# A linear-attention kernel on eight cores: the key stage moved to the front, the folded weights made behind its tiles 3 to 6

## The chip, the cores and the metric

The kernel runs on 8 cores of one Trainium2 chip (two dies of four cores). Each core takes one of 8 batch entries and runs the same program on it. The time is that of the slowest core, in device microseconds. The engines are called as in the profile: PE (TensorE, matrix products), PEld (its weight loads), DVE (VectorE), ACT (ScalarE), POOL (GpSimd), SP (SyncE, which issues most transfers).

## The reference

Per batch entry, x has 2048 tokens of 512 values:

```
q = softmax(x Wq) over features      k = softmax(x Wk) over tokens      v = x Wv
ctx = (k^T v) * scale                y = (q ctx) / 512
x1  = layernorm(x + y Wo + bo)
w   = int4-quantised kernel
out = layernorm(x1 + x1 w + bias + (x1 a) b)
```

## The kernel before

**Arithmetic.** The output of k^T v is followed by Wo, so the kernel folds Wv and Wo into one matrix and needs x^T exp(k) in place of k^T v. Nearly every fp32 product is made of "pieces": a high piece, rounded to fp32r by ScalarE (`activation` with copy), and a low piece, the rest, by VectorE (`low`, line 639). One product of 128 x 512 over a depth of 512 is then 12 matmuls: four chunks `c` times high x high, high x low, low x high (`product`, lines 865 to 873). A plain fp32 matmul shows as two instructions in the profile.

**Tiles.** The tokens are 16 tiles of 128 (TILES). Weights of 512 rows are 4 chunks of 128 (CH).

**The order** of all work is written out by hand in `walk` (lines 67 to 249): each engine passes through the same list of steps and runs those that it has a function for. The engines meet through semaphores; the waits stand in the steps. Each engine runs its own instructions in order.

**The start, before the change.** SP issues in this order: four blocks of WvTo (512 KB each: 128 rows of Wv transposed and of Wo), Wk (1024 KB, one transfer, one semaphore), x^T of tile 0, of tile 1, of tiles 2 and 3, of tiles 4 to 7, Wq, x^T of tiles 8 to 11, a, b, the FFN kernel, x^T of tiles 12 to 15, bo (lines 369 to 392). Then, tile by tile, it loads the plain x rows into the place of the x^T that has been split (step K of SP, line 394). PE makes two warm-up products on zeros (`warm`, line 878; WARM = 2), then the fold: block 0 as four plain fp32 products as soon as it is loaded (line 890), blocks 1 to 3 from pieces, 12 products each (lines 892 to 898), into the four banks SUMS. ACT and DVE make the pieces of blocks 1 to 3 (steps VO), then of the four chunks of Wk (steps WK), then of x tiles 0, 1, 2 (steps X).

**The key stage.** For each tile t: the split of tile t+3 (X), the product of tile t with Wk on PE (step K, 12 products into one of two PROJ banks), its store by ACT into `keys` and the running maximum by DVE. Between them lie small steps: the split of the folded weights (VO_split, behind tiles 0 to 3), of Wq (WQ, tiles 4 to 7; the low pieces by POOL), the quantisation of the FFN kernel (quantise, tiles 8 to 11), a_split, b_split. The raw weights lie in `keys`: Wk in its tiles 0 to 3, the blocks of WvTo in tiles 4 to 11, Wq in 12 to 15; the pieces of WvTo lie in `xp` at the tiles 8 to 15, so that the split of x tile 8 waits until the fold is done.

**After it** come the query projection of 16 tiles (Q), x^T exp(k) (G), the product with the folded weights (M), and then attention output, layer norms and FFN tile by tile (A, Y, N1, U, F, Z, N2). None of that is touched.

Of the kernel before, what the change touches and what calls it, by code (L numbers as in the profile page):

```python
# [18 lines left out]
P = 128  # L19
# [29 lines left out]
WARM = 2  # L49
# [7 lines left out]
LATE_TURNED_AT = {7: 11, 8: 12, 9: 13, 10: 14, 11: 15}  # L57

# [8 lines left out]
def walk(do):  # L67
# [184 lines left out]
def build(nc, x, xT, Wq, Wk, WvTo, bo, kernel, a6, b6, out):  # L252
# [4 lines left out]
    with ctx:  # L257
# [3 lines left out]
        def sem(name):  # L261
# [83 lines left out]
        wk_loaded, wq_loaded, ffn_loaded, ab_loaded, bo_loaded = (  # L345
            sem(f"{n}_loaded") for n in ("wk", "wq", "ffn", "ab", "bo"))
# [21 lines left out]
        def _(sp):  # L368
            def setup():
# [20 lines left out]
                xt(5)  # L390
# [113 lines left out]
        def _(act):  # L504
            copy, identity, exp = ACT.Copy, ACT.Identity, ACT.Exp

            def VO(m):
                if m == 0:
                    return
# [4 lines left out]
            def WK(c):  # L514
                act.wait_ge(wk_loaded, 16)
                nc.scalar.activation(wk[:, HI, c, :], wk32[:, c, :], copy).then_inc(S["wk_high"], 1)

            def X(t):
                act.wait_ge(xt_loaded[load_of(t)], 16)
                if t == TILES - 2 * CH:  # L520

                    act.wait_ge(S["vo_psum"], CH - 1)
                nc.scalar.activation(xp[:, t, HI, :], rows[:, t, :], copy).then_inc(S["xt_high"], 1)

            def K(t):
                act.wait_ge(S["k_psum"], t + 1)
                if t >= TILES - CH:

                    act.wait_ge(S["wq_high"], CH)
                    act.wait_ge(S["wq_low"], CH)  # L530
                nc.scalar.activation(keys[:, t, :], PROJ[t % 2][:, :], copy).then_inc(S["k_stored"], 1)  # L531

            def VO_split(c):
                act.wait_ge(S["vo_psum"], CH - 1)
# [94 lines left out]
            walk({"VO": VO, "WK": WK, "X": X, "K": K, "VO_split": VO_split, "a_split": a_split, "b_split": b_split,  # L629
# [4 lines left out]
        def _(dve):  # L634
# [14 lines left out]
            def VO(m):  # L649
                if m == 0:  # L650
                    return
# [403 lines left out]
```

## Time and profile before

| | |
|---|---|
| Median of 3 runs | 278.95 us (278.75 to 279.87) |
| The profiled execution: its own time | 279.81 us |
| Its span, first to last instruction of the slowest core (core 6) | 277.5 us |
| Spans of the eight cores | 274.7 to 277.5 us |
| PE, DVE, ACT, POOL busy | 97%, 65%, 44%, 30% of the span |
| Mean granted clock of TensorE | 0.882 to 0.889 of full on the eight cores |

The span is that of one execution, which was among the longer ones. A busy PE means that a matmul was in it; the time of one matmul depends on the clock, of which the profile gives the granted part for each stretch. The duration of a single matmul in a row includes its way through the array; the distance from one start to the next is what it costs in a stream.

### The profile page before, as it was taken

The numbers are of one execution on the slowest core, as the hardware profiler recorded it, in microseconds if no ns is written. First come the engines' busy times: TensorE is split into PE (matmuls) and PEld (weight loads), VectorE is DVE, ScalarE is ACT, GpSimd is POOL, SyncE is SP. The second block draws the span as 40 slices with busy tenths as digits, with TensorE's granted clock in tenths as the row PEclk, the third lists the DMA queues.
The fourth block names the chain that finished last, engine by engine and source line by source line (L and its number), as shares of the span: only waits on it lengthen the run. The fifth ranks groups of instructions, "written<-read, shape, count | busy, mean of one in ns | idle before, by whom it ended". The sixth has DMA issues, their size and how long they took to land.

```text
span 277.5 us, 3417 instructions; the slowest of 8 cores (274.7 to 277.5 us)
## 1 busy us (share of the span) xinstructions
PE 268.8 (97%) x1097; PEld 219.1 (79%) x1097; DVE 179.4 (65%) x336; ACT 122.0 (44%) x217; POOL 83.3 (30%) x146
## 2 busy tenths in 40 slices
PE   6999999999999999999999999999999999999991
PEld 2588888888888888888888888888888888887781
DVE  0554667694347687456744645776778878888784
ACT  1463555342374466535642412254333536355622
POOL 1000024000033133213220000113565587667942
PEclk9988888888888888888888888999999999999997
DMA  7999995221003223212121020255636645553533
GB/s 173 256 341 311 302 311 179 75 77 39 2 0 95 58 76 125 64 41 76 38 75 39 2 77 0 76 168 164 200 124 182 178 146 163 160 173 129 190 115 114
DMA packets 32369, 35.48 MB, mean 128 GB/s; under 512 B 3328, under 2 KB 19840, under 8 KB 32352
## 3 DMA queue, kind: packets, MB, share of 16 engines
q1 hardware_dynamic: 27744, 26.88, 34.0%
q10 hardware_dynamic: 4608, 8.39, 8.0%
q8 instruction: 9, 0.15, 0.2%
q14 instruction: 8, 0.07, 0.1%
HBM read 22.68 MB, written 12.58 MB: 127 GB/s over the span
## 4 chain that ended last, share of the span: by engine, by line
PE 76%; DVE 7%; POOL 5%; DMA 4%; issue 3%; ACT 3%; SPq 1%; ACTq 0%; POOLq 0%; DVEq 0%
PE bank L870 16%; PE bank L871 16%; PE bank L872 16%; PE bank L936 6%; PE bank L934 6%; PE bank L935 6%; PE bank L1006 3%; PE bank L890 2%; POOL xp L474 2%; DVE moments L805 2%; DMA keys<-in_WvTo 2%; DVE x_turned L736 1%; DMA turned<-x_turned 1%; POOL stats L481 1%; ACT rows L619 1%
## 5 line engine op out<-in xcount | busy, mean ns | idle before, releaser
L464 POOL TENSOR_TENSOR keys<-keys,kmax 128x512 f32<-128x512 f32 x16 | 20.6, 1288 | 70.3 <-DVE xnp L639 28.8
L1006 PE MATMUL bank<-wk,xp 128*128 128x512 f32 (+1 forms) x136 | 32.2, 379 | 0.0
L1006 PEld LDWEIGHTS bank<-wk,xp 128*128 128x128 f32 x136 | 24.4, 188 | 4.9
L872 PE MATMUL bank<-wk,xp 128*128 128x512 f32 x64 | 27.7, 433 | 0.0
L870 PE MATMUL bank<-wk,xp 128*128 128x512 f32 x64 | 27.7, 433 | 0.0
L871 PE MATMUL bank<-wk,xp 128*128 128x512 f32 x64 | 27.7, 433 | 0.0
L870 PE MATMUL bank<-wq,xp 128*128 128x512 f32 x64 | 27.3, 427 | 0.0
L619 ACT ACTIVATE rows<-rows,stats 128x512 f32<-128x512 f32 x16 | 13.1, 816 | 32.0 <-POOL stats L486 31.4
L871 PE MATMUL bank<-wq,xp 128*128 128x512 f32 x64 | 27.1, 423 | 0.0
L872 PE MATMUL bank<-wq,xp 128*128 128x512 f32 x64 | 27.0, 423 | 0.0
L568 ACT ACTIVATE exp_q<-bank,q_negmax 128x512 f32<-128x512 f32 x16 | 10.9, 683 | 34.3 <-DVE q_negmax L732 31.7
L870 PE MATMUL bank<-attn,xp 128*128 128x512 f32 x64 | 25.4, 397 | 0.0
L871 PE MATMUL bank<-attn,xp 128*128 128x512 f32 x64 | 25.3, 395 | 0.0
L872 PE MATMUL bank<-attn,xp 128*128 128x512 f32 x64 | 25.3, 395 | 0.0
L479 POOL TENSOR_TENSOR stats<-stats,eps 128x1 f32<-128x1 f32 x32 | 6.1, 191 | 58.0 <-DVE stats L807 56.9
L474 POOL TENSOR_TENSOR xp<-keys,xp 128x512 fp32r<-128x512 f32 x16 | 20.7, 1294 | 6.1 <-ACT xp L614 5.9
L805 DVE BATCH_NORM_STATS2 moments<-rows 128x6 f32<-128x512 f32 x31 | 21.5, 694 | 1.1
L531 ACT ACTIVATE keys<-bank 128x512 f32<-128x512 f32 x16 | 9.6, 597 | 28.7 <-PE bank L872 28.7
L670 DVE TENSOR_TENSOR kmax<-kmax,keys 128x512 f32<-128x512 f32 x15 | 10.4, 691 | 13.7 <-ACT keys L531 13.6
L936 PE MATMUL bank<-ekp,xnp 128*128 128x512 f32 x44 | 19.1, 434 | 0.0
L935 PE MATMUL bank<-ekp,xnp 128*128 128x512 f32 x44 | 19.1, 433 | 0.0
L934 PE MATMUL bank<-ekp,xnp 128*128 128x512 f32 x44 | 19.1, 433 | 0.0
(125 smaller groups left out, 578.3 us busy)
## 6 DMA issues: line engine op xcount, KB each, us to landing
rows<-in_x SPq DMA_DIRECT2D x16, 256.0 KB, 7.3
turned<-ffn ACTq DMA_DIRECT2D x16, 256.0 KB, 2.0
ffn<-turned SPq DMA_DIRECT2D x64, 64.0 KB, 2.2
turned<-x_turned ACTq DMA_DIRECT2D x16, 256.0 KB, 2.9
keys<-turned SPq DMA_DIRECT2D x64, 64.0 KB, 2.5
out_dram<-rows SPq DMA_DIRECT2D x16, 256.0 KB, 2.5
rows<-in_xT SPq DMA_DIRECT2D x3, 1024.0 KB, 17.7
keys<-in_WvTo SPq DMA_DIRECT2D x4, 512.0 KB, 7.7
```

The lines of the kernel that those rows point to most:

```text
L464: tt(keys[:, j, :], keys[:, j, :], kshift[:, :], ALU.subtract).then_inc(S["k_shifted"], 1)
L474: tt(by_chunk(xp[:, t, LO, :]), by_token(x1_raw[:, t % X1_RAW, :]), by_chunk(xp[:, t, HI, :]).bitcast(fp32), ALU.subtract).then_inc(S["x1T ...
L568: nc.scalar.activation(exp_q[t % 2][:, :], PROJ[t % 2][:, :], exp, bias=q_negmax[:, t:t + 1], accum_out=q_sum[:, t:t + 1]).then_inc(S["q_e ...
L619: nc.scalar.activation(rows[:, t, :], rows[:, t, :], identity, bias=stats1[:, t, 3:4], scale=stats1[:, t, 2:3]).then_inc(S["x1_ready"], 1)
L805: V.bn_stats(place, v).then_inc(seen, 1)
L870: mm(bank, left(HI, c), right(HI, c), start=c == 0, stop=False)
L871: mm(bank, left(HI, c), right(LO, c), start=False, stop=False)
L872: last = mm(bank, left(LO, c), right(HI, c), start=False, stop=c == CH - 1)
L934: mm(SUMS[c][:, :], high, ekp[k][:, HI, :], start=j == 0, stop=False)
L935: mm(SUMS[c][:, :], high, ekp[k][:, LO, :], start=False, stop=False)
L936: last = mm(SUMS[c][:, :], low, ekp[k][:, HI, :], start=False, stop=end)
L1006: mm(bank[:, part], xp[:, t, piece, chunk(c)], ffn[:, HI, c, part], start=c == 0 and piece == HI, stop=False)
```

## The change

- In `walk` the four VO steps no longer stand ahead of all. The order is: warm-up, x tile 0, the four chunks of Wk, then the key tiles. x tile t+1 is split behind key tile t - 1 (one tile ahead) for the first tiles, two ahead from tile 7 on.
- The fold's block m is made behind key tile 3 + m, for m = 0 to 3, its pieces by ACT and DVE ahead of the store of that tile. Block 0 is made from pieces too: its four plain fp32 products go, 12 products on pieces come.
- Wk is loaded as four chunks of 256 KB with a semaphore each, behind x^T of tile 0; PE's first key tile waits chunk by chunk. The blocks of WvTo are loaded behind x^T of tiles 1 to 3. x^T of tiles 8 to 11 goes behind Wq, a, b and the kernel.
- WQ is done behind tiles 5 and 6 (two each), quantise behind 6 to 9, a_split at 7, VO_split behind 9 to 12, b_split at 11.
- Five warm-up products in place of two.
- The waits follow: x tiles 8 to 15 wait for the fold's block that lies where they go, the stores of tiles 0 to 11 wait for the pieces of the raw weights under them.

```
-WARM = 2
+WARM = 5
+FOLD_AT = 3
+WQ_AT = {5: (0, 1), 6: (2, 3)}
+QUANTISE_AT, A_SPLIT_AT, VO_SPLIT_AT, B_SPLIT_AT = 6, 7, 9, 11
...
-    for m in range(CH):
-        step("VO", m)
+    step("warm")
+    step("X", 0)
     for c in range(CH):
         step("WK", c)
-    step("X", 0)
-    step("X", 1)
-    step("X", 2)
     for t in range(TILES):
-        if t + 3 < TILES:
-            step("X", t + 3)
+        if t < FOLD_AT or t == FOLD_AT + CH:
+            step("X", t + 1)
+        if t >= FOLD_AT + CH and t + 2 < TILES:
+            step("X", t + 2)
+        folds = FOLD_AT <= t < FOLD_AT + CH
+        if folds:
+            step("VO_pieces", t - FOLD_AT)
         step("K", t)
-        if t < CH:
-            step("VO_split", t)
-        elif t < 2 * CH:
-            step("WQ", t - CH)
-        elif t < 3 * CH:
-            step("quantise", t - 2 * CH)
-        if t == 2 * CH - 2:
+        if folds:
+            step("X", t + 1)
+            step("VO", t - FOLD_AT)
+        for c in WQ_AT.get(t, ()):
+            step("WQ", c)
+        if QUANTISE_AT <= t < QUANTISE_AT + CH:
+            step("quantise", t - QUANTISE_AT)
+        if t == A_SPLIT_AT:
             step("a_split")
-        if t == 3 * CH:
+        if VO_SPLIT_AT <= t < VO_SPLIT_AT + CH:
+            step("VO_split", t - VO_SPLIT_AT)
+        if t == B_SPLIT_AT:
             step("b_split")
...
-                for m in range(CH):
-                    vo(m)
-                sp.dma_start(wk32, Wk.rearrange("(c p) n -> p c n", p=P)).then_inc(wk_loaded, 16)
                 xt(0)
+                for c in range(CH):
+                    sp.dma_start(wk32[:, c, :], Wk[chunk(c), :]).then_inc(wk_loaded[c], 16)
                 xt(1)
                 xt(2)
+                vo(0)
+                vo(1)
                 xt(3)
+                vo(2)
+                vo(3)
                 sp.dma_start(wq32, Wq.rearrange("(c p) n -> p c n", p=P)).then_inc(wq_loaded, 16)
-                xt(4)
                 sp.dma_start(a32, a6).then_inc(ab_loaded, 16)
                 sp.dma_start(b32, b6).then_inc(ab_loaded, 16)
                 sp.dma_start(ffn32[:, :, :], kernel.rearrange("(c p) n -> p c n", p=P)).then_inc(ffn_loaded, 16)
+                xt(4)
                 xt(5)
...
             def X(t):
                 act.wait_ge(xt_loaded[load_of(t)], 16)
-                if t == TILES - 2 * CH:
-                    act.wait_ge(S["vo_psum"], CH - 1)
+                if t >= TILES - 2 * CH:
+                    act.wait_ge(S["vo_psum"], (t - (TILES - 2 * CH)) // 2 + 1)
...
             def K(t):
                 act.wait_ge(S["k_psum"], t + 1)
-                if t >= TILES - CH:
+                if t < CH:
+                    act.wait_ge(S["wk_low"], t + 1)
+                elif t < TILES - CH:
+                    act.wait_ge(S["vop_low"], 2 * ((t - CH) // 2 + 1))
+                else:
                     act.wait_ge(S["wq_high"], CH)
                     act.wait_ge(S["wq_low"], CH)
...
             def VO(m):
-                if m == 0:
-                    warm()
-                    pe.wait_ge(vo_loaded[m], 16)
-                    for c in range(CH):
-                        mm(SUMS[c][:, :], vo32[:, m, WV, chunk(c)], vo32[:, m, WO, :], start=True, stop=False)
-                    return
-                pe.wait_ge(S["vop_low"], 2 * m)
+                pe.wait_ge(S["vop_low"], 2 * m + 2)
...
             def K(t):
-                if t == 0:
-                    pe.wait_ge(S["wk_low"], CH)
+                def pieces_there(c):
+                    if t == 0:
+                        pe.wait_ge(S["wk_low"], c + 1)
                 pe.wait_ge(S["xt_low"], t + 1)
```

## Rows read from the trace of the kernel before

**Rows 1.** The cores: span and mean granted clock of each.
```profile
core 2: 276.7 us, clock 0.886
core 3: 276.8 us, clock 0.886
...
core 6: 277.5 us, clock 0.885
```

**Rows 2.** The page, core 6: busy time by engine, and bytes moved in 40 slices.
```profile
PE 268.8 (97%) x1097; PEld 219.1 (79%) x1097; DVE 179.4 (65%) x336; ACT 122.0 (44%) x217; POOL 83.3 (30%) x146
...
GB/s 173 256 341 311 302 311 179 75 77 39 2 0 95 58 76 125 64 41 76 38 75 39 2 77 0 76 168 164 200 124 182 178 146 163 160 173 129 190 115 114
```

**Rows 3.** Timeline of PE, core 6: start us, us, what, idle before and releaser.
```profile
1.44 2.92 PE L882 MATMUL bank<-kmax 128*128 128x384 f32 x4 [1.44 <-DVE kmax L642]
...
5.28 6.53 PE L890 MATMUL bank<-keys 128*128 128x512 f32 x8 [0.92 <-DMA keys<-in_WvTo]
...
11.88 0.40 PE L896 MATMUL bank<-xp 128*128 128x512 f32 x1
...
14.16 0.41 PE L897 MATMUL bank<-xp 128*128 128x512 f32 x1
...
20.70 0.43 PE L870 MATMUL bank<-wk,xp 128*128 128x512 f32 x1
...
71.11 0.43 PE L870 MATMUL bank<-wq,xp 128*128 128x512 f32 x1
```

**Rows 4.** Line 890 on core 3: duration ns min/median/max, first and last start us.
```profile
L890 PE MATMUL bank<-keys x8: 592/592/697, 6.4 to 9.5; 128*128 128x512 f32 x8
```

**Rows 5.** Stretches of core 6 (busy by engine, PEclk, DMA share, GB/s).
```profile
2.00:12.00 10.00, 9.08 (x14) 3.69 (x13) 2.80 (x5) 3.20 (x7) 0.00 (x0) 1.00 1.00 257
...
14.00:18.00 4.00, 4.00 (x17) 3.34 (x16) 2.03 (x4) 2.19 (x4) 0.00 (x0) 0.83 1.05 349
20.00:170.00 150.00, 150.00 (x581) 125.21 (x580) 89.77 (x145) 68.55 (x130) 26.15 (x21) 0.81 0.32 97
```

**Rows 6.** A stretch of core 3, the same columns.
```profile
10.50:11.00 0.50, 0.50 (x3) 0.42 (x3) 0.00 (x0) 0.14 (x1) 0.00 (x0) 0.82 1.09 332
```

**Rows 7.** Timeline of ACT, core 6: what each loaded block released.
```profile
8.32 1.15 ACT L512 ACTIVATE xp<-keys 128x512 fp32r<-128x512 f32 x2 [6.31 <-DMA keys<-in_WvTo]
9.83 2.43 ACT L512 ACTIVATE xp<-keys 128x512 fp32r<-128x512 f32 x4 [0.36 <-DMA keys<-in_WvTo]
15.31 2.19 ACT L516 ACTIVATE wk<-keys 128x512 fp32r<-128x512 f32 x4 [3.05 <-DMA keys<-in_Wk]
18.06 1.28 ACT L523 ACTIVATE xp<-rows 128x512 fp32r<-128x512 f32 x2 [0.56 <-DMA rows<-in_xT]
```

**Rows 8.** Timeline of ACT, core 3: blocks 1 and 2 of the folded weights.
```profile
7.98 1.15 ACT L512 ACTIVATE xp<-keys 128x512 fp32r<-128x512 f32 x2 [5.96 <-DMA keys<-in_WvTo]
10.86 2.41 ACT L512 ACTIVATE xp<-keys 128x512 fp32r<-128x512 f32 x4 [1.73 <-DMA keys<-in_WvTo]
```

**Rows 9.** Timeline of ACT, core 2: block 2.
```profile
10.16 1.15 ACT L512 ACTIVATE xp<-keys 128x512 fp32r<-128x512 f32 x2 [2.66 <-DMA keys<-in_WvTo]
```

**Rows 10.** Timeline of DVE, core 6: the low pieces of Wk.
```profile
15.97 2.50 DVE L639 TENSOR_TENSOR wk<-keys,wk 128x512 fp32r<-128x512 f32 x4 [2.90 <-ACT wk L516]
```

**Rows 11.** Timeline of PE, core 2 and then core 3: the first query product.
```profile
69.51 0.43 PE L870 MATMUL bank<-wq,xp 128*128 128x512 f32 x1
...
70.73 0.43 PE L870 MATMUL bank<-wq,xp 128*128 128x512 f32 x1
```

**Rows 12.** Timeline of ACT and DVE, core 6, in the key stage.
```profile
27.20 0.60 ACT L531 ACTIVATE keys<-bank 128x512 f32<-128x512 f32 x1 [1.55 <-PE bank L872]
...
50.50 2.28 DVE L699 TENSOR_REDUCE w_abs<-ffn 128x1 f32<-128x2048 f32 x1
...
55.46 0.15 DVE L703 TENSOR_SCALAR w_scale<-w_max 128x1 f32<-128x1 f32 x1 [1.48 <-POOL w_max L450]
```

**Rows 13.** Timeline of SP, core 6: the first four issues.
```profile
0.73 2.02 SPq L371 DMA_DIRECT2D keys<-in_WvTo  x4
```

More of the change, by code:

```diff
@@ L344, in build @@
         vo_loaded = [sem(f"vo_loaded{m}") for m in range(CH)]
-        wk_loaded, wq_loaded, ffn_loaded, ab_loaded, bo_loaded = (
-            sem(f"{n}_loaded") for n in ("wk", "wq", "ffn", "ab", "bo"))
+        wk_loaded = [sem(f"wk_loaded{c}") for c in range(CH)]
+        wq_loaded, ffn_loaded, ab_loaded, bo_loaded = (
+            sem(f"{n}_loaded") for n in ("wq", "ffn", "ab", "bo"))
         xt_loaded = [sem(f"xt_loaded{k}") for k in range(len(XT_LOADS))]
@@ L505, in _, with VO_pieces @@
             copy, identity, exp = ACT.Copy, ACT.Identity, ACT.Exp
-            def VO(m):
-                if m == 0:
-                    return
+            def VO_pieces(m):
                 act.wait_ge(vo_loaded[m], 16)
@@ L514, in WK @@
             def WK(c):
-                act.wait_ge(wk_loaded, 16)
+                act.wait_ge(wk_loaded[c], 16)
                 nc.scalar.activation(wk[:, HI, c, :], wk32[:, c, :], copy).then_inc(S["wk_high"], 1)
@@ L533, in VO_split @@
             def VO_split(c):
-                act.wait_ge(S["vo_psum"], CH - 1)
+                act.wait_ge(S["vo_psum"], CH)
                 nc.scalar.activation(wvo[:, HI, c, :], SUMS[c][:, :], copy).then_inc(S["vo_high"], 1)
@@ L627, in N2 @@
                                      scale=stats2[:, t, 2:3]).then_inc(S["out_ready"], 1)
-            walk({"VO": VO, "WK": WK, "X": X, "K": K, "VO_split": VO_split, "a_split": a_split, "b_split": b_split,
+            walk({"VO_pieces": VO_pieces, "WK": WK, "X": X, "K": K, "VO_split": VO_split, "a_split": a_split, "b_split": b_split,
                   "Uhigh": Uhigh, "WQ": WQ, "ffn_split": ffn_split, "Qx": Qx, "TP": TP, "W": W, "W1": W1, "KB": KB,
@@ L647, in setup, with VO_pieces @@
                 V.memset(one_rows[LOW_ROWS, :], 0.0).then_inc(S["ones_set"], 1)
-            def VO(m):
-                if m == 0:
-                    return
+            def VO_pieces(m):
                 for w in (WV, WO):
-                    dve.wait_ge(S["vop_high"], 2 * m - 1 + w)
+                    dve.wait_ge(S["vop_high"], 2 * m + 1 + w)
                     low(vop[:, m, w, LO, :], vo32[:, m, w, :], vop[:, m, w, HI, :]).then_inc(S["vop_low"], 1)
@@ L849, in N2 @@
                                     ALU.subtract, ALU.mult).then_inc(S["last_ready"], 1)
-            walk({"setup": setup, "VO": VO, "WK": WK, "X": X, "K": K, "VO_split": VO_split, "a_split": a_split,
+            walk({"setup": setup, "VO_pieces": VO_pieces, "WK": WK, "X": X, "K": K, "VO_split": VO_split, "a_split": a_split,
                   "b_split": b_split, "Ulow": Ulow, "quantise": quantise, "KM": KM, "Qx": Qx, "W": W, "W1": W1,
@@ L884, in VO @@
             def VO(m):
-                if m == 0:
-                    warm()
-                    pe.wait_ge(vo_loaded[m], 16)
-                    for c in range(CH):
-                        mm(SUMS[c][:, :], vo32[:, m, WV, chunk(c)], vo32[:, m, WO, :], start=True, stop=False)
-                    return
-                pe.wait_ge(S["vop_low"], 2 * m)
+                pe.wait_ge(S["vop_low"], 2 * m + 2)
                 for c in range(CH):
                     high, low = vop[:, m, WV, HI, chunk(c)], vop[:, m, WV, LO, chunk(c)]
-                    mm(SUMS[c][:, :], high, vop[:, m, WO, HI, :], start=False, stop=False)
+                    mm(SUMS[c][:, :], high, vop[:, m, WO, HI, :], start=m == 0, stop=False)
                     mm(SUMS[c][:, :], high, vop[:, m, WO, LO, :], start=False, stop=False)
@@ L905, in K @@
                     pe.wait_ge(S["k_stored"], t - 1)
-                product(PROJ[t % 2][:, :], from_xp(t), lambda piece, c: wk[:, piece, c, :]).then_inc(S["k_psum"], 1)
+                product(PROJ[t % 2][:, :], from_xp(t), lambda piece, c: wk[:, piece, c, :], pieces_there
+                        ).then_inc(S["k_psum"], 1)
             def KT():
@@ L1019, in F @@
                     feed(bank, half)
-            walk({"VO": VO, "K": K, "U": U, "KT": KT, "KB": KB, "Q": Q, "G": G, "KS": KS, "M": M, "A": A, "F": F})
+            walk({"warm": warm, "VO": VO, "K": K, "U": U, "KT": KT, "KB": KB, "Q": Q, "G": G, "KS": KS, "M": M, "A": A, "F": F})
 def kernel(L0_attn_x, L0_attn_Wq, L0_attn_Wk, L0_attn_Wv, L0_attn_Wo, L0_attn_bo, L0_ffn_kernel, L0_ffn_bias,
```

## The prediction

> **What bounds the kernel now.** I read the cores first. The slowest, core 6, has a span of 277.5 us and cores 2 and 3 are within 0.8 us of it [rows 1], so a change that helps one core and not the others is worth little. TensorE is busy for 97% of the span [rows 2]: what counts is when its unbroken stream of products starts and how many products are in it.
>
> The timeline of PE shows that stream. Two warm-up products start at 1.44 us, the four plain fp32 products of the first weight block take from 5.28 to 11.8 us, then come 36 products of block 1 to 3, the first key product at 20.70 and the first query product at 71.11 [rows 3]. From 20.70 to 71.11 are 192 products with no gap, 0.2625 us each. The stretch view says why so slow: the granted clock is 0.81 of full from 20 to 170 us [rows 5]. Before it fell, ten products took 2.28 us, from 11.88 to 14.16: 0.23 us each [rows 3]. On core 3 it had fallen by 10.5 us [rows 6], on core 6 after 14 us.
>
> Now the fp32 block: on core 3 it took 6.4 to about 9.9 us, with products of 592 ns [rows 4]; on core 6 it took 6.53 us, about 0.85 us a pass [rows 3]. That is the level of 1.2 GHz against 2.4 GHz: core 6 had worked 2.9 us, stood 0.9 us and was still on the low level, core 3 was not. So core 6 loses some 3 us there that core 3 does not. But core 3 then waits for its data and ends its key stage only 0.4 us earlier, at 70.73; core 2 at 69.51 [rows 11].
>
> **The change, part by part.**
>
> *The fp32 block becomes a block of pieces.* Removed: four fp32 products, 6.53 us on core 6, about 3.5 us on core 3. Added: 12 products at 0.2625, 3.15 us. On ScalarE and VectorE two more splits each, 1.15 and 1.29 us, beside PE.
>
> *Order.* Before, PE uses the wait for data: it needs only 0.5 MB for its first real product. After, all real work waits for x tile 0 and Wk, 1.25 MB, for key tile 0, and for 1.5 MB for key tile 1. Here is the term that decides. The bytes come no sooner, they are only others. In the kernel before 1.5 MB is the third weight block. ScalarE starts on it at 9.83 us on core 6 [rows 7], 10.86 on core 3 [rows 8], 10.16 on core 2 [rows 9]. From a landing to both pieces it takes 0.66 us to VectorE's start (15.31 to 15.97) and 0.69 us there, with the hand-over 1.4 us [rows 7, 10]. So tile 1's first product comes at 11.2, 12.3 and 11.6 us. The other limit is Wk's last chunk, 1.25 MB: on core 3 halfway between 7.98 and 10.86 [rows 8], 9.4 us, plus 1.4, plus three products of 0.23: 11.5, before 12.3. On core 6, halfway between 8.32 and 9.83 [rows 7], 9.1 us, it gives 11.2, the same as the other limit.
>
> *From there* come 15 key tiles and 4 blocks, 228 products. At 0.2625 us: 59.9 us.
>
> *Clock credit.* Products issued before the granted clock falls cost 0.23 in place of 0.2625. Before it fell at 10.5 us on core 3 and after 14 us on core 6 [rows 5, 6]. The real products now begin 2 to 3 us later, so I let it fall at 13 to 14.5 us. Ends: no credit (it falls at 11), and 0.8 us (it stays until 18). Nearest row is core 6's, 3 us at full clock: 0.4 us.
>
> The page "TensorE: Matmul & The Clock Gate" of the Trainium skill, in its Part 1, has a peak-current limiter that takes a die to 13/16 once three of its cores run dense matmuls, and says that all-zero operands do not trip it; the trace agrees with the 0.81, and by this rule the added zero warm-ups would not bring the fall forward and the credit would lie at its upper half, 0.4 to 0.8 us.
>
> *Warm-up.* A fp32 product of 512 columns took 1.7 us at the low level on core 6 [rows 3], so one of 384 takes 1.28. Five of them from 1.44 us on end at 7.8. The nine products of tile 0 on Wk's first three chunks then reach to 9.9 us, and the last chunk's pieces come at 10.5 on core 6: the warm-up costs nothing, with 0.6 us to spare. It is also a floor: tile 1 can't start before 7.8 + 12 x 0.23 = 10.6 us on a core that stays at 1.2 GHz for all of it.
>
> *The key stage's covers.* With x only one tile ahead, a tile's split now follows the store of the tile two before. The store begins just as the products end (27.20 us [rows 12]); next activation 0.5 us later, VectorE's maximum and low part after it: 2 us, under 3.15 us of products. Cover 1.1 us at 0.81 clock, 0.7 at full clock. For the weight blocks two activations more fit beside a block. VectorE's first quantise step, 2.28 us [rows 12], now sits ahead of x tile 8: after 1.9 us for tile 6's maximum and x tile 7, and with 0.7 of its own the low part is ready 4.9 us after key tile 6 ends, needed after 6.3 (block 3 and tile 7). The wait on GpSimd's reduction, 2.7 us from 52.8 to 55.46 [rows 12], falls behind tile 7's maximum and is over by then. I cost all of this at nothing; if one cover were gone it would cost about 1 us once.
>
> *DMA queue.* Three issues more on SyncE, about 0.5 us each [rows 13]; the six up to 1.5 MB are out by 4.1 us. Wq, a, b and the kernel now go ahead of x tiles 8 to 11: with these 8.8 million bytes of the queue, at 173, 256, 341, 311 and 302 GB/s in slices of 6.9 us [rows 2] landed by 33 us. They are needed about 2 us after key tile 6 ends: 11.2 + 6 tiles and 3 blocks of 3.15 + 2, at 41. The x rows loaded after each split are wanted only after the key stage. Nothing.
>
> *Sum.* First query product: core 6 11.2 + 59.9 - 0.4 = 70.7 (before 71.1); core 3 71.8 (70.7); core 2 71.1 (69.5). The rest was 277.5 - 71.1 = 206.4 us on core 6, 206.1 on core 3 and 207.2 on core 2 [rows 1, 3, 11], unchanged. Spans 277.1, 277.9 and 278.3. The late packets of cores 2 and 3 need not fall on them again, nor core 2's longer rest: I take the middle, 277.7. The profiled execution's time is 279.8, 2.3 us over its span: 280.0 us. That execution is 0.9 us above the median of 278.95, and I do not take those 0.9 off: what makes the kernel before long in one execution, a core at 1.2 GHz in its fp32 block, is gone after the change, and what sets the time then, late packets, is there in each. 280.0 is 0.4% over the median. A measurement of this kernel tells about 0.5%, 1.4 us, from no change.
>
> **Rivals.**
>
> *Bytes and clock both come early.* The last packets of a load are late now; without that lag 1.5 MB (1.57 million bytes) land at 8.1 us by the mean rate of 257 GB/s from 2 us on, and at 6.5 by the 349 GB/s seen from 14 to 18 us [rows 5]. Then the warm-up is the limit: 10.6 us for tile 1 where the clock rises late, 278.7 us. Only where every core leaves 1.2 GHz as early as core 3 did, at about 5 us, does the warm-up end at 6.4 and tile 1 start at 9.1; with 0.8 us of credit that is 9.1 + 59.9 - 0.8 + 206.4 + 2.3 = 276.9 us. The point for faster by over 0.5% is tile 1 at 9.4 us, or at 9.8 with that credit, on all cores. Against: on the three cores the block came 1.7 to 2.8 us behind the mean rate, and core 6 worked at 1.2 GHz long after core 3 had left it. Chance 0.22, of which 0.14 is faster by over 0.5% and 0.08 within.
>
> *The slower side: the last packets of the small loads lag.* PE now has nothing to do while 1.5 MB is missing. Point: landing after 11.1 us on the slowest core passes 280.35 us. For: core 3's 10.86 is already close, and on core 6 the 256 KB of x tile 0 came 2.75 us after Wk, 18.06 against 15.31 [rows 7]. With that lag on core 3: tile 1 at 15.0, 282.7 us. Chance 0.13.
>
> The page "DMA: Bandwidth & Descriptors" of the Trainium skill, section "Bandwidth", wants loads of 1 MiB and gives 138 GB/s at 64 KB against 341 at 1 MB; at a guess of 240 GB/s for 256 KB, an estimate from these two, 1.5 MB would come 0.4 us later than at the row's 257. The row of 349 GB/s speaks against it.
>
> *The clock is on 1.2 GHz at tile 0.* PE then has gaps while it waits for Wk chunks. If tile 1 and a part of tile 0 ran at half the speed, 15 products times 0.2: 3 us, 283 us. Against: the five warm-ups follow on each other without a gap, and core 3 kept its level over 2 us of standing before 6.4. Chance 0.03.
>
> *A cover in the key stage fails*, by about 1 us, or the stage does not begin "at once" in any useful sense: the latter is the forecast itself. Chance of the former 0.06, of which 0.04 stays within 0.5%: 279.5 to 281 us.
>
> **How the numbers follow.** Forecast, a start bound by the landing of 1.5 MB near today's: 0.56, from 279.4 (core 6 slowest) to 280.6, and to 281.0 without the credit; of it 0.37 within 0.5% of 278.95, 0.19 over 280.35. With the rivals: faster 0.14, same 0.37 + 0.08 + 0.04 = 0.49, slower 0.19 + 0.13 + 0.03 + 0.02 = 0.37. The range from 277.6 to 281.6 leaves out the part of the first rival that is faster and the upper part of the second.
>
> **What would show it.** First key product near 8 us, gaps of PE up to about 11 us, all released by VectorE's pieces and behind them by DMA; tile 1's first product between 10.2 and 12.3 us on each core; no gap of PE from there to the first query product, which comes between 70 and 72 us; no fp32 product outside the warm-up, and every core at 2.4 GHz by 8 us. I am wrong if tile 1 starts before 9.4 us on all cores, if PE waits in the key stage for splits, if the granted clock falls later than 18 us, or if the rest after the first query product is not 206 us.

## The result and the profile after

Measured before any experiment, six executions each: ratio 0.9525 of the kernel before, 95% interval 0.9492 to 0.9558. My forecast of 280.0 us with a range from 277.6 to 281.6 was wrong, on the side of too slow. Four of the six executions, 280.7 to 292.3 us, had one or two neighbouring pairs of cores with a mean granted clock of 0.81 to 0.89, and the ratio is formed from the other two, 265.03 and 266.21 us, while the kernel before had no execution under 278.07; over all six the medians are 282.6 us after the change and 278.9 before.

Here are some of the changed kernel's cores, which answer to [rows 1] (0.885 before):

```profile
core 2: 261.0 us, clock 0.988
core 3: 258.4 us, clock 0.998
core 4: 262.7 us, clock 0.984
```

Its page, the busy time and the granted clock in 40 slices, core 4; the first answers to [rows 2]:

```profile
PE 250.4 (95%) x1107; PEld 202.6 (77%) x1107; DVE 178.7 (68%) x338; ACT 123.0 (47%) x219; POOL 84.2 (32%) x146
...
PEclk9999999779999999999999999999999999999998
```

Stretches of core 4, to be held against [rows 5] (busy by engine, then the granted clock, DMA share, GB/s):

```profile
20.00:30.00 10.00, 10.00 (x46) 8.28 (x45) 4.69 (x8) 3.38 (x7) 0.00 (x0) 1.00 0.98 295
51.00:57.00 6.00, 6.00 (x16) 4.73 (x17) 5.22 (x7) 0.55 (x2) 0.00 (x0) 0.57 0.38 89
60.00:170.00 110.00, 110.00 (x490) 90.34 (x489) 73.57 (x131) 55.93 (x108) 21.98 (x20) 1.00 0.22 66
```

**Where the time went.** In the kernel before the clock was at 0.81 from the start of the key stage to past 170 us [rows 5]. Here it is at 1.00 in all of it, with a dip to 1.2 GHz at 49.4 to 56.2 us. At 0.81 a product of the key stage cost 0.2625 us. Here the 156 products from key tile 1 to the pause of PE described below take 0.2313 us each on core 4 (10.66 to 46.73 us). For the 228 products up to the first query product that is 7.1 us less, and from there to the end it is 192.8 us in place of 206.4, 13.6 less: together about 21 us, more than all that I had reckoned with.

**The start** came nearly as forecast. Timeline of PE on core 4, from the warm-up to key tile 1, whose first product stands at 10.66 (the answer to [rows 3]):

```profile
7.77 0.49 PE L885 MATMUL bank<-wk,xp 128*128 128x512 f32 x1 [0.39 <-DVE wk L656]
...
9.86 0.50 PE L885 MATMUL bank<-wk,xp 128*128 128x512 f32 x1 [0.20 <-DVE wk L656]
...
10.66 0.43 PE L885 MATMUL bank<-wk,xp 128*128 128x512 f32 x1
```

PE waits for Wk's pieces in steps, so in the 3.5 us ahead of tile 1 it is at full clock but has pauses (stretch of core 4):

```profile
7.00:10.50 3.50, 2.90 (x11) 1.46 (x9) 2.73 (x4) 1.90 (x3) 0.00 (x0) 1.00 1.02 298
```

Tile 1 begins at 10.66 on core 4, 11.26 on core 3 and 11.16 on core 2, between 10.66 and 11.41 on all eight. ScalarE started on x tile 1 at 9.18 to 9.89 us.

**A gap that I had not seen** stands on all cores, 1.8 to 4.3 us long. Timeline of PE on core 4:

```profile
50.99 0.79 PE L885 MATMUL bank<-wk,xp 128*128 128x512 f32 x1 [4.26 <-DVE xp L656]
51.59 0.63 PE L886 MATMUL bank<-wk,xp 128*128 128x512 f32 x1
52.01 0.63 PE L887 MATMUL bank<-wk,xp 128*128 128x512 f32 x1
```

VectorE:

```profile
48.53 0.15 DVE L718 TENSOR_SCALAR w_scale<-w_max 128x1 f32<-128x1 f32 x1 [5.87 <-POOL w_max L463]
...
50.25 0.69 DVE L656 TENSOR_TENSOR xp<-rows,xp 128x512 fp32r<-128x512 f32 x1
```

And GpSimd:

```profile
37.29 2.62 POOL L468 TENSOR_TENSOR wq<-keys,wq 128x512 fp32r<-128x512 f32 x2 [2.37 <-ACT wq L572]
48.09 0.41 POOL L463 PARTITION_ALL_REDUCE w_max<-w_abs  x1 [8.18 <-issue]
```

Read it from the bottom: GpSimd ends its last product at 39.9 and starts the reduction 8.2 us later; VectorE stands 5.87 us for the result, ahead of the low piece of x tile 10; PE stands 4.26 us for that piece, and then its products are 0.42 us apart, so the core is back at 1.2 GHz. The input of the reduction was not late: VectorE had it ready at 39.7 us. In the kernel before the same pause of GpSimd was 6.4 us (timeline of GpSimd on core 6), but VectorE stood only 1.48 us for the result [rows 12], and PE ran through it without a wait:

```profile
47.31 1.29 POOL L455 TENSOR_TENSOR wq<-keys,wq 128x512 fp32r<-128x512 f32 x1 [1.88 <-ACT wq L555]
55.02 0.41 POOL L450 PARTITION_ALL_REDUCE w_max<-w_abs  x1 [6.42 <-issue]
```

The page "GPSIMD Engine Reference" of the Trainium skill, section 2.1, says that the first call of a freshly loaded GpSimd kernel pays about 6 us with no visible instruction; the traces agree in size, 5.7 to 6.5 us on the cores of before and 5.7 to 8.2 on those of after, counted from GpSimd's last product and not from the reduction's input.

The first query product comes at 69.90 on core 4 and 65.66 on core 3 (timeline of PE, core 4 and then core 3):

```profile
69.90 0.39 PE L885 MATMUL bank<-wq,xp 128*128 128x512 f32 x1
...
65.66 0.39 PE L885 MATMUL bank<-wq,xp 128*128 128x512 f32 x1
```

From 10.66, 228 products at 0.2313 us are 52.7 and end at 63.4 on core 4; the gap of 4.3 and about 2.2 us lost to the low clock behind it explain the rest. From the first query product to the end are 192.8 and 192.7 us, against 206.4 on core 6 and 206.1 on core 3 before.

### The profile page after: what moved, and what is told of

Its sections match the earlier page's. It is cut to its first block, busy times and chain, and to the rows that moved or that the text cites. A ratio compares the mean times of both kernels' runs of the same rounds, so it can differ in the third digit from the quotient of the medians.

```text
span 262.7 us, 3463 instructions; the slowest of 8 cores (258.4 to 262.7 us)
## 1 busy us (share of the span) xinstructions
PE 250.4 (95%) x1107; PEld 202.6 (77%) x1107; DVE 178.7 (68%) x338; ACT 123.0 (47%) x219; POOL 84.2 (32%) x146
## 4 chain that ended last, share of the span: by engine, by line
PE 67%; DVE 9%; POOL 8%; issue 7%; ACT 4%; DMA 2%; ACTq 1%; SPq 1%; POOLq 0%; DVEq 0%
PE bank L885 14%; PE bank L887 14%; PE bank L886 14%; PE bank L947 6%; PE bank L945 6%; PE bank L946 6%; POOL xp L487 3%; PE bank L1017 3%; DMA keys<-in_Wk 2%; DVE moments L820 2%; POOL stats L494 2%; DVE x_turned L751 2%; ACT rows L636 2%; DVE rows L839 1%; ACT xp L631 1%
## 5 line engine op out<-in xcount | busy, mean ns | idle before, releaser
L885 PE MATMUL bank<-wk,xp 128*128 128x512 f32 x64 | 26.7, 417 | 4.9 <-DVE xp L656 4.3
L1017 PEld LDWEIGHTS bank<-wk,xp 128*128 128x128 f32 x136 | 24.4, 188 | 4.8
L886 PE MATMUL bank<-wk,xp 128*128 128x512 f32 x64 | 25.9, 404 | 0.0
L887 PE MATMUL bank<-wk,xp 128*128 128x512 f32 x64 | 25.8, 404 | 0.0
L885 PE MATMUL bank<-wq,xp 128*128 128x512 f32 x64 | 25.2, 394 | 0.0
L887 PE MATMUL bank<-wq,xp 128*128 128x512 f32 x64 | 25.0, 391 | 0.0
L886 PE MATMUL bank<-wq,xp 128*128 128x512 f32 x64 | 25.0, 390 | 0.0
L885 PEld LDWEIGHTS bank<-wk,xp 128*128 128x128 f32 x64 | 12.7, 198 | 9.4 <-DVE xp L656 4.9
L494 POOL TENSOR_TENSOR stats<-stats,half_neg 128x1 f32<-128x1 f32 x32 | 17.7, 553 | 2.5
L947 PE MATMUL bank<-ekp,xnp 128*128 128x512 f32 x44 | 17.3, 392 | 0.0
```

The source lines that it names most:

```text
L494: tt(stats[:, t, 2:3], stats[:, t, 1:2], half_neg[:, :], ALU.pow).then_inc(rstd, 1)
L885: mm(bank, left(HI, c), right(HI, c), start=c == 0, stop=False)
L886: mm(bank, left(HI, c), right(LO, c), start=False, stop=False)
L887: last = mm(bank, left(LO, c), right(HI, c), start=False, stop=c == CH - 1)
L947: last = mm(SUMS[c][:, :], low, ekp[k][:, HI, :], start=False, stop=end)
L1017: mm(bank[:, part], xp[:, t, piece, chunk(c)], ffn[:, HI, c, part], start=c == 0 and piece == HI, stop=False)
```

## The experiments

A "fall" below is one pair of neighbouring cores (0 and 1, 2 and 3, ...) with a mean granted clock under 0.93 in one execution; no pair was ever split. Each run gives the clocks of all its executions, so four pairs in each. Runs measured side by side, always with the kernel before among them, form a group; there are five.

| kernel | pairs fallen | us where none fell | us where one fell |
|---|---|---|---|
| before, groups 1 to 3 | 124 of 180 | no such execution | 278.7 to 281.5 |
| before, groups 4 and 5 | 29 of 184 | 258.4 to 261.6 (25 of 46) | from 277.0 |
| after, first measurement | 5 of 24 | 265.0, 266.2 | from 280.7 |
| after again, group 5 | 1 of 24 | 264.5 to 266.7 | 281.9 |
| warm-up 5 in before | 48 of 48 | none | 279.8 to 283.5 |
| warm-up 2 in after | 2 of 28 | 264.5 to 266.0 | 283.6 |
| old order, block 0 from pieces, warm-up 2 | 1 of 20 | 259.8 to 260.7 | 280.9 |
| the same, warm-up 5 | 47 of 48 | none | from 279.1 |
| the same, warm-up 8 | 15 of 24 | none | 280.4 to 281.3 |
| the same, warm-up 5, thinned | 0 of 16 | 261.9 to 263.3 | none |
| the same, warm-up 0 (groups 4, 5) | 0 of 96 | 259.6 to 261.2 | none |
| after + 4 fp32 products, real data | 20 of 20 | none | 283.1 to 284.3 |
| after + 4 fp32 products, zeros | 0 of 16 | 264.6 to 267.3 | none |
| after + 12 fp32r products, real data | 16 of 16 | none | 283.2 to 284.4 |
| after, block 0 plain fp32 behind tile 3 | 4 of 24 | 263.5, 263.6 | from 280.9 |
| after, quantisation moved | 4 of 24 | 261.5 to 262.7 | 280.2 to 280.9 |
| the same + 4 fp32 products, zeros | 2 of 24 | 262.7 to 264.0 | 281.9, 282.3 |
| before, fp32 block thinned (groups 4, 5) | 0 of 88 | 259.3 to 261.5 | none |
| before, blocks 1 and 2 thinned | 3 of 20 | 261.9 to 262.3 | 282.4 |

### Group 1: what brings the fall

My first theory was that plain fp32 products on real data bring it, since the change takes the only such block out. Rivals: cores that rise to 2.4 GHz in the midst of real products, and the unbroken fold.

`e1_warm5`, before with `WARM = 5`:

> The kernel before with five warm-up products, nothing else. Theory A (plain fp32 products on real data bring the fall of the granted clock to 0.81): the fp32 block is still there, so all cores stay near 0.886 and the time near 279 us. Theory B (cores that rise from 1.2 to 2.4 GHz in the midst of real products bring it): the rise now comes under the zeros, clock near 0.99 on most cores and 263 to 267 us. Theory C (the unbroken fold of 36 products on weights brings it): clock 0.886, 279 us.

All 48 pairs fell, 280.1 us, ratio 1.0026 [1.0014, 1.0038]. This struck the theory of the rise: the cores rose under zeros and fell all the same, more often than with two warm-ups.

`e2_warm2`, after with `WARM = 2`:

> The kernel after with two warm-up products in place of five. Theory A: no fp32 product on real data, clock near 0.99, 264 to 267 us. Theory B: late cores rise in the midst of key tile 0 or 1, clock 0.886 on most cores, 279 to 283 us. Theory C: the fold is still broken up between key tiles, clock near 0.99, 264 to 267 us.

2 of 28, 265.8 us, ratio 0.9491. The three added warm-ups are not what keeps the clock up.

`e3_pieces0`, the old order with the block-0 part of the change alone:

```
 def VO(m):
-    if m == 0: pe.wait_ge(vo_loaded[m], 16); 4 plain fp32 products; return
-    pe.wait_ge(S["vop_low"], 2 * m)
+    pe.wait_ge(S["vop_low"], 2 * m + 2)
...
-    mm(SUMS[c], high, vop[:, m, WO, HI, :], start=False, ...)
+    mm(SUMS[c], high, vop[:, m, WO, HI, :], start=m == 0, ...)
```

> The kernel before, but block 0 of the fold is made from pieces too (12 products in place of 4 plain fp32 ones), two warm-ups, old order. Theory A: clock near 0.99, about 266 us. Theory B: late cores rise under the fold, clock 0.886, about 280 us. Theory C: 48 unbroken products on weights, clock 0.886, 279 to 281 us.

1 of 20 pairs, 260.25 us, ratio 0.9315 [0.9296, 0.9334]. It beats the kernel before and e2 in that group, and its key stage has no gap on seven cores and one of 1.2 us on core 3. On core 2:

```profile
1.44 2.93 PE L878 MATMUL bank<-kmax 128*128 128x384 f32 x4 [1.44 <-DVE kmax L640]
7.72 0.50 PE L886 MATMUL bank<-xp 128*128 128x512 f32 x1 [3.35 <-DVE xp L637]
...
9.10 0.63 PE L887 MATMUL bank<-xp 128*128 128x512 f32 x1
9.53 0.63 PE L888 MATMUL bank<-xp 128*128 128x512 f32 x1
```

The pieces are there at 7.7 us, and by 9.1 the products are 0.43 us apart, the level of 1.2 GHz. Seven of the eight cores do a part of these first products at 1.2 GHz. The eighth, core 3, does them at 2.4 GHz without a pause from 6.32 us on, and keeps its clock:

```profile
6.50:12.00 5.50, 5.50 (x25) 4.52 (x26) 3.47 (x6) 3.44 (x6) 0.00 (x0) 1.00 0.99 287
```

`e4_fp32_real`, after with

```
+    pe.wait_ge(wk_loaded[0], 16)
+    for c in range(CH):
+        mm(TURN[1], wk32[:, 0, chunk(c)], wk32[:, 0, :], start=True, stop=True)
```

behind the warm-ups:

> The kernel after with four plain fp32 products of the first chunk of Wk with itself added behind the warm-ups; their result is used by nothing. Theory A: the fall to 0.81 is back, clock 0.886, 280 to 283 us. Theories B and C: clock near 0.99, at most 1 us over the kernel after, 265 to 267 us.

20 of 20, 283.7 us, ratio 1.0156. PE now has no pause between 6.85 us and key tile 0, and by 12 us the clock is down (timeline of PE on core 2, then its stretches):

```profile
6.85 3.60 PE L900 MATMUL bank<-keys 128*128 128x512 f32 x8
9.89 0.79 PE L885 MATMUL bank<-wk,xp 128*128 128x512 f32 x1
```

```profile
10.00:12.00 2.00, 2.00 (x9) 1.47 (x8) 1.33 (x2) 0.63 (x1) 0.00 (x0) 0.91 0.97 317
20.00:170.00 150.00, 149.58 (x578) 124.29 (x577) 89.13 (x146) 69.47 (x133) 26.68 (x21) 0.81 0.33 97
```

In the falls all four went as the fp32 theory said; in its time e3 was 6 us quicker than expected. The theory was struck all the same in the next group.

### Group 2: the fp32 theory falls

`e5_fp32_block0`, after with block 0 of the fold by four plain fp32 products on raw weights, at its new place behind key tile 3; this undoes one part of the change alone:

```
 def VO(m):
+    if m == 0: pe.wait_ge(vo_loaded[m], 16); 4 plain fp32 products; return
-    pe.wait_ge(S["vop_low"], 2 * m + 2)
+    pe.wait_ge(S["vop_low"], 2 * m)
```

> The kernel after, but the fold's block 0 is again four plain fp32 products on raw weights, now at its new place behind key tile 3 (near 20 us). Theory A (plain fp32 products on real data bring the fall, wherever they stand, and the clock then stays low for the 160 to 164 us that four traces show): the fall comes at 22 to 27 us, the rise near 187, clock 0.886, 279 to 283 us. Rival (only fp32 products at the very start do it, together with the first loads or the rise from 1.2 GHz): no fall, clock near 0.99, 264 to 267 us.

4 of 24 pairs, much as in the changed kernel (5 of 24); ratio of the executions without a fall 0.9435 [0.9394, 0.9476]. Plain fp32 products behind key tile 3 bring no more falls.

`e6_fp32_zeros`, e4 with `kmax`, which holds zeros, in place of `wk32`:

> The kernel after with four plain fp32 products of 512 columns on zeros behind the warm-ups, at the place and with the wait of the run that had them on real data. If the data matters: no fall in most executions, clock near 0.99, 265 to 268 us. If the form of the instruction or the time that the product takes matters: fall near 11 us, clock 0.886, 283 us.

0 of 16, 265.3 us. With the same instructions in the same place, the data decides.

`e8_pieces0_warm5`, e3 with `WARM = 5`:

> The old order with block 0 from pieces and five warm-up products, to see whether an early rise to 2.4 GHz helps where the clock does not fall to 0.81. Theory: the slowest cores of the two-warm-up form rose at 11 to 13 us; with five all rise by 8, which saves 1 to 2 us: 258.5 to 259.5 us. Rival: the first pieces come at 7.7 us and the warm-ups end by 7.8, but the stream is then bound by the loads of the next blocks, 260.2 us as with two.

47 of 48 pairs fell, 279.8 us, ratio 1.0020, with no plain fp32 product on real data in it. Both expectations missed. Core 0, timeline of PE, then stretches:

```profile
1.44 5.47 PE L878 MATMUL bank<-kmax 128*128 128x384 f32 x10 [1.44 <-DVE kmax L640]
7.44 0.50 PE L886 MATMUL bank<-xp 128*128 128x512 f32 x1 [0.52 <-DVE xp L637]
7.78 0.40 PE L887 MATMUL bank<-xp 128*128 128x512 f32 x1
```

```profile
8.00:11.00 3.00, 3.00 (x15) 2.47 (x14) 2.01 (x4) 1.79 (x5) 0.00 (x0) 1.00 1.02 325
11.00:12.00 1.00, 1.00 (x6) 0.84 (x5) 0.94 (x2) 1.00 (x2) 0.00 (x0) 0.93 0.99 291
12.00:13.00 1.00, 1.00 (x6) 0.82 (x5) 0.93 (x2) 0.13 (x1) 0.00 (x0) 0.81 0.86 250
```

Compare with e3: the same pieces, at nearly the same time; but here they run at 2.4 GHz at once and without a pause, on all cores. So a new theory, D: the fall comes where products on real data run densely at 2.4 GHz in the first 11 us or so. Core 3 of e3 did so too and did not fall, while core 2 of its pair was at 1.2 GHz; so the theory can hold for pairs at most, not for a core alone.

`e7_reduce_covered`, the other question, after with

```
-        if QUANTISE_AT <= t < QUANTISE_AT + CH:
-            step("quantise", t - QUANTISE_AT)
+        if t == QUANTISE_AT:
+            step("quantise", 0)
+        if QUANTISE_AT + 3 <= t < QUANTISE_AT + CH + 2:
+            step("quantise", t - QUANTISE_AT - 2)
```

> The kernel after with the quantisation's second to fourth step moved from tiles 7, 8, 9 to tiles 9, 10, 11, so that VectorE does not wait for GpSimd's reduction ahead of x tile 10. If that wait makes the gap of PE near 47 us (1.8 to 4.3 us) and the spell at 1.2 GHz behind it: no gap, no spell, 3 to 5 us less than the kernel after's 265, so 260 to 262 us in the executions without a fall. If the gap comes from the late load of x tiles 8 to 11: no change.

Where no pair fell 261.5, 262.2 and 262.7 us against 264.5 to 266.7 of the changed kernel, so about 3 us less; 4 of 24 pairs fell. GpSimd's pause is still there, 5.6 to 6.5 us long, but the wait for it is no longer ahead of an x tile, and the gap and the spell at 1.2 GHz are gone on the four cores of the trace without a fall. A smaller wait has come: 1.1 us at 59.4 us, for an x piece that stands behind `b_split` on VectorE. Core 0, the waits of PE, then its timeline:

```profile
PE bank L887 <- DVE xp L658: 1.1, 1, 1.1
```

```profile
59.40 0.50 PE L887 MATMUL bank<-wk,xp 128*128 128x512 f32 x1 [1.09 <-DVE xp L658]
```

### Group 3: theory D

`e10_old_zeros8`, e3 with `WARM = 8`:

> The old order with block 0 from pieces and eight warm-up products on zeros in place of five, so that the unbroken fold starts near 9 to 10 us, not at 7.5. Theory D (the clock falls where products on real data run without a pause at 2.4 GHz from about 7 us on, that is, too soon after the start; a later start is harmless): few or no pairs of cores fall, 259 to 261 us. Theory C again (48 unbroken products on weights do it, whenever they start, if the cores are at 2.4 GHz): all pairs fall, 281 us.

15 of 24 pairs, 280.9 us: between the two expectations. The stream starts at 7.9 to 9.2 us, later than e8's 6.5 to 8.0 but mostly not at the 9 to 10 us of the plan, and more than a third of the pairs (9 of 24) stays up. In the trace the cores that fell had started at 8.4 to 9.2 us and those that stayed up at 7.9 to 8.8, all at 2.4 GHz, so within this execution the start did not decide it. It also shows the price of a fall beside its absence, 21 us of span:

```profile
die 0 (median of its cores): 256.7 us, clock 0.995
die 1 (median of its cores): 278.1 us, clock 0.888
```

`e11_fp32r_filler`, after with

```
+    pe.wait_ge(S["wk_low"], 1)
+    for i in range(12):
+        mm(TURN[1], wk[:, HI, 0, chunk(i % CH)], wk[:, i // CH % 2, 0, :], start=True, stop=True)
```

> The kernel after with 12 fp32r products on pieces of Wk's first chunk between the warm-ups and key tile 0, so that PE works on real data without a pause from about 7 us on; their result is used by nothing. Theory D: it falls as with the plain fp32 products, on nearly all pairs, 281 to 284 us. Theory A, kept to an early place (only plain fp32 products do it): no more falls than the kernel after has, one pair in five, 264 to 267 us where none falls.

16 of 16, 283.7 us, ratio 1.014. Together with e4 and e6: in this place what counts is real data without a pause, in either form of product.

`e13_thinned`, e8 with a product of 128 columns on zeros behind two of three products of blocks 0 and 1:

```
     mm(SUMS[c], high, vop[:, m, WO, HI, :], ...)
+    if m < 2: mm(TURN[0][:, 0:P], kmax[:, 0:P], kmax[:, 0:P], start=True, stop=True)
     mm(SUMS[c], high, vop[:, m, WO, LO, :], ...)
+    if m < 2: mm(TURN[0][:, 0:P], kmax[:, 0:P], kmax[:, 0:P], start=True, stop=True)
```

> The old order with block 0 from pieces and five warm-ups (nearly all pairs fell), with a product of 128 columns on zeros behind two of three products of blocks 0 and 1, so that PE has no pause and stays at 2.4 GHz but less of its time goes to real data until about 15 us. Theory D in the form that the density of real products in the first us counts: clearly fewer falls than 47 of 48, 262 to 264 us where none falls. Form in which only the time of the first real product counts: nearly all fall, 283 us.

0 of 16, 262.2 us. Core 0, timeline of PE, then one stretch:

```profile
7.48 0.50 PE L886 MATMUL bank<-xp 128*128 128x512 f32 x1 [0.17 <-DVE xp L637]
7.82 0.38 PE L888 MATMUL bank<-kmax 128*128 128x128 f32 x2
7.96 0.48 PE L889 MATMUL bank<-xp 128*128 128x512 f32 x1
```

```profile
20.00:170.00 150.00, 149.12 (x661) 122.40 (x660) 100.48 (x167) 73.26 (x140) 28.78 (x27) 1.00 0.36 109
```

The first real product comes as early as in e8, at 2.4 GHz, on the same data; only some of the time between goes to zeros. 47 of 48 became 0 of 16.

`e12_zeros_covered`, e6 and e7 together:

> The two helpful variants of the kernel after together: four plain fp32 products on zeros ahead of key tile 0, and the quantisation's later steps at tiles 9, 10, 11. Theory D: key tile 0 runs without a pause only from 9.5 us on, no pair falls, and the gap near 47 us is gone: 261 to 262.5 us in nearly all executions. Rival (the falls of the kernel after have nothing to do with its first 11 us): one pair in five falls, so half of the executions are near 281.

262.7 to 264.0 us where no pair fell, more than expected and only about 2 us less than e6; and 2 of 24 pairs did fall, so zeros ahead of tile 0 do not exclude falls. Whether they make them rarer than the changed kernel's 6 of 48, these counts (2 of 40 with e6) do not show.

### Group 4: what it is in the kernel before

`e14_thin_block0`, before with a product of 256 columns on zeros behind each plain fp32 product:

```
     mm(SUMS[c], vo32[:, m, WV, chunk(c)], vo32[:, m, WO, :], start=True, stop=False)
+    mm(TURN[0][:, 0:2 * P], kmax[:, 0:P], kmax[:, 0:2 * P], start=True, stop=True)
```

> The kernel before with a product of 256 columns on zeros behind each of the four plain fp32 products of block 0; blocks 1 to 3 as they were. If the fp32 block carries the fall (it is the first work on real data), thinning it helps: clearly fewer falls than two pairs in three, some executions with none at 260 to 262 us. If the unbroken pieces behind it carry it: two pairs in three as before, 280 to 281 us.

0 of 40, 260.2 us, 0.4% above the kernel before in its executions without a fall.

`e15_thin_blocks12`, before with zeros behind two of three products of blocks 1 and 2, as in e13 with `if m < 3`:

> The kernel before with a product of 128 columns on zeros behind two of three products of blocks 1 and 2; the fp32 block as it was. If the pieces from 9 to 15 us carry the fall: hardly any pair falls, 261 to 263 us. If the fp32 block carries it: two pairs in three as before, 282 us.

3 of 20. The kernel before fell on 12 of 92 pairs in this group, which is as often, so the run decides neither expectation. The profile was of an execution with falls, and it shows that they are of pairs (2 and 3, 6 and 7), not of a die (span and mean granted clock of each core):

```profile
core 2: 278.0 us, clock 0.888
core 3: 280.2 us, clock 0.889
core 4: 259.7 us, clock 0.994
core 5: 256.8 us, clock 0.996
core 6: 278.7 us, clock 0.891
core 7: 277.8 us, clock 0.891
```

`e16_pieces0_warm0`, e3 with `WARM = 0`:

> The old order with block 0 from pieces and no warm-up product at all. By theory D the cores then do the first real products at 1.2 GHz, which thins them by itself: no pair falls. The time is 260 to 261.5 us, since more of the fold runs at 1.2 GHz than with two warm-ups (260.25). Rival: the rise to 2.4 GHz in the midst of real products, now on all cores at nearly one time, makes the fall: most pairs, 281 us.

0 of 48, 260.1 us. All cores rise from 1.2 to 2.4 GHz while real products run (at 9.0 to 13.3 us in the trace), and no clock falls. With e1 that speaks twice against the theory of the rise.

But in this group the kernel before itself fell on 12 of 92 pairs only, and 12 of its 23 executions had no fall and took 258.4 to 260.3 us.

### Group 5: the three beside the kernel before once more

> The changed kernel itself once more, beside the two candidates and the kernel before on one chip. On the chips where the kernel before fell on two pairs of cores in three: one pair in five falls, 265 to 266 us where none does, 281 to 285 us where one does. If the last chip's kind is met again, where the kernel before has executions without a fall at 258.4 to 260.3 us, the changed kernel is slower there: about 265 against 259.5, ratio 1.02.

> The kernel before with its fp32 block thinned by zeros, once more: the last chip let the kernel before fall on one pair in eight only, so that its 0 of 40 weighs less. If the fp32 block carries the fall: nearly no pair falls here either, 260 us. If the unbroken pieces behind it do: one pair in three or more, with most executions at 280 us.

> The old order with block 0 from pieces and no warm-up, once more for the same reason. Theory D: no pair or hardly one falls on any chip, 260 us. If its 0 of 48 came from the chip: about one pair in five falls.

The kernel before fell on 17 of 92 pairs here. This was the chip of group 1, where it had fallen on 46 of 68, so the chip does not explain it. The kernel before without a fall has a median of 259.1 us (13 executions), the changed kernel 265.2 (5 executions): ratio 1.0225 [1.0169, 1.0281]. The changed kernel is **slower** there; whether by more than 2% is unclear. One of its six executions had a fall. e14 and e16 had no fall in 48 pairs each, at 260.5 and 260.35 us.

## Why the prediction was wrong

**The start: right, but for one sign.** "Tile 1's first product between 10.2 and 12.3 us" came at 10.66 to 11.41, while the first key product came at 6.1 to 7.4 us and not near 8; the pauses of PE before it are released by pieces of Wk and x. (Two sums of my rivals are off by a little: tile 1 at 10.6 us gives 278.8, not 278.7, and at 15.0 us 282.9, not 282.7.) The fp32 block's 1.2 GHz, which I took for the kernel's loss, is gone as said.

**The clock credit: the step that failed.** I gave the granted clock a fall at 13 to 14.5 us and a credit of 0.4, at most 0.8 us. That the fall could stay away was in none of my cases, though [rows 5] and [rows 6] showed its price. In its place the runs showed a fall that comes at 9 to 16 us or stays away: the changed kernel has 5 of 24 pairs fallen, and 1 of 24 later, against 124 of 180 of the kernel before in groups 1 to 3. Where it stays away a core's span is 21 us shorter: 7.1 us up to the first query product, where my credit had 0.4, and 13.6 us in the rest, which I had left unchanged. I had looked at one execution in which all eight cores had fallen, and had taken that for what eight busy cores do.

Why it mostly stays away in the changed kernel: its first real products have pauses, 11 products in the 3.5 us ahead of tile 1 on core 4 against 15 in 3.0 us in e8, which fell (core 0). Where real products were added there (e4, e11), all pairs fell; zeros in their place (e6) brought no fall. Two warm-ups in place of five change nothing in it (e2), and taking out the fp32 block does it also in the old order, with two warm-ups (e3) but not with five (e8).

The page "TensorE: Matmul & The Clock Gate" of the Trainium skill, Part 1, has that limiter for a whole die and lets it hold while the load lasts. The traces differ: pairs fall alone, as in e15, and the rise comes 160 to 164 us after the fall in each pair that a trace shows, in the midst of the same load. In e15's trace the rise came at 168.9 on core 6, with PE fully busy, 6.7 us before the attention stage began (stretches of core 6, PE):

```profile
168.50:169.00 0.50, 0.50 (x4) 0.85 0.00 0
169.00:169.50 0.50, 0.50 (x4) 1.00 0.00 0
```

Not every execution is like that: in four of them, none with a trace, one or two pairs had a mean clock of 0.81 over the whole run (the 292.3 us of the changed kernel, with cores 0 and 1 at 0.814 and 0.815, is one), which agrees with "holds it while the load lasts" in that page of the Trainium skill.

That page of the Trainium skill also says that all-zero operands do not trip the limiter; e6 agrees, with 0 of 16 against 20 of 20 in e4.

**With the fall the sum came near, and mostly too low.** Where the fall did come, the changed kernel took 280.7, 281.9, 284.5, 284.7 and 292.3 us against 280.0; only the first lies in my range. Its fallen cores had spans of 278.1 and 278.4 us there and 277.0 to 282.3 in the next three, against the forecast 277.1 to 278.3. No trace shows a fallen core of the changed kernel, so what the others lost stays open. In the traces of e4 and e11, where all its cores fell, tile 1 to the first query product took 60.3 to 61.4 us, against 59.9 less the credit in my sum.

**The key stage's covers: wrong, and wrongly read.** I wrote that the wait on GpSimd's reduction "is over by then", since I counted 2.7 us from the reduction's input. Counted from GpSimd's last product the pause is 5.7 to 8.2 us long; its result then stood ahead of x tile 10. It cost 1.8 to 4.3 us of PE, and a return to 1.2 GHz for 3.4 us on three cores and 6.8 on one; e7 puts it at about 3 us in the time. My rival had it at 1 us. With it the sign "no gap of PE" failed, and the first query product came at 65.7 to 69.9 us, not between 70 and 72: the gap hid a part of what the clock gave, so core 4's 69.9, close to the forecast 70.7, is luck.

**Warm-up, DMA queue: right.** Behind the start no load holds up the key stage; the last waits for one are ScalarE's of 0.2 us and less, at 11.6 us.

**The rest after the first query product**: 206 forecast, 192.7 measured, the clock again.

**Sorted by falls, the change is slower in both cases.** In group 5, without a fall 265.2 against 259.1 us, of which e7 takes back about 3; with one, a single execution of 281.9 against 277.0 to 280.2 in nine of ten (the tenth took 292.2). There is no trace of the kernel before without a fall, but e3 is the old order with the same number of products: its first query product comes at 62.3 to 64.6 us, against 65.7 to 69.9 in the changed kernel and 64.6 to 65.5 on e7's cores that kept their clock, and the rest behind it takes 192.6 to 193.9 us in e3 and 192.7 to 194.6 in the changed kernel. So the new order gained nothing; what it lost lies ahead of the query stage. The ratio of 0.95 compares the changed kernel without a fall to the kernel before with one. Groups 1 to 3 compare in that way too; group 5, in which the kernel before had executions without a fall, gives 1.02.

**What stays open.** Why the kernel before fell on two pairs in three in groups 1 to 3 and on one in six in groups 4 and 5. The companions differ: groups 1 to 3 each held a kernel that fell on all pairs or all but one, groups 4 and 5 none; that is only an observation. So e14 and e15 do not settle quite which part of its start carries the fall: in the same groups the kernel before had 29 of 184, against 0 of 88 with the fp32 block thinned and 3 of 20 with the blocks behind it thinned. It speaks for the fp32 block. e16's 0 of 96 is from these two groups too, and no form with five warm-ups ran beside it. Theory D tells how often a kernel falls, not whether a pair falls in one execution, and by what it works no run shows. e10's 15 of 24 between e8's 47 of 48 and none leaves it open how much the time of the start counts.

## What to carry to other kernels

Before comparing two kernels that are bound by TensorE on all cores, sort their executions by each core's mean granted clock: here the clock is worth 20 us of 280, and the change itself costs 6. To keep the clock up in this kernel, do not start real products densely at full speed: e16, with no warm-up at all, lost nothing against e3's two warm-ups and never fell in 96 pairs, while five warm-ups ahead of the same stream fell in 47 of 48. These are counts from different groups; inside one group stand e3's 1 of 20 against e1's 48 of 48 and e4's 20 of 20. When a step with a wait is moved, take the length of the wait from the last work of the engine that it waits for and not only from the arrival of the input, and look at what is queued behind the waiting instruction.

## What the runs showed of the hardware

- The granted clock falls to 0.81 by pairs of cores, at 9 to 16 us, and stays there for 160 to 164 us in every trace that has it (52 cores in eight traces); the two cores of a pair fall and rise 0.2 us apart. Four executions without a trace had a pair at 0.81 for the whole run, and took 290.6 to 292.3 us.
- Four plain fp32 products on real data behind the warm-ups, 3.6 us of PE on core 2, cost 18 us at the end, and the same four on zeros nothing (283.7 against 265.3 us).
- More warm-up can be worse: the kernel before with five in place of two fell on every pair, 48 of 48 against 46 of 68 beside it.
- A product of 128 columns on zeros between real ones, 0.14 us to the next, is enough to turn 47 of 48 falls into 0 of 16, at about 2 us of the time (262.2 us against e3's 260.25).
- GpSimd's first reduction starts 5.6 to 8.2 us after its last ordinary product (before, after and e7, all cores), though in the changed kernel its input was there at the end of that product (core 4).
